# y of batch 2 from rounded parts, the low parts of the mix on VectorE, and TensorE transposes moved

**Profiler page.** One profiled execution on the slowest core, in us unless ns is written; L12 is line 12 of the kernel. 1 busy time (PEld: TensorE's weight loads), 2 busy tenths in 40 slices (PEclk: granted clock), 3 DMA queues, 4 the chain that ended last, 5 costly groups with the idle time before them and its releaser, 6 DMA issues.

```text
span 96.5 us, 1620 instructions
## 1 busy us (share of the span) xinstructions
PE 91.1 (94%) x564; PEld 78.3 (81%) x564; DVE 62.6 (65%) x172; ACT 38.9 (40%) x75; POOL 9.4 (10%) x15
## 2 busy tenths in 40 slices
PE   3999899999999999999999999999999999999960
PEld 2489799984676695699899889989989988999950
DVE  2002429678978791899995988778678754376470
ACT  4002435449496052802940790673277015121010
POOL 0770000000019920000000000000000000000000
PEclk9999999999999999999999999999999999999999
DMA  1999999999999940089966900200020020020006
GB/s 12 306 414 252 399 422 433 420 416 417 401 382 346 402 197 12 0 245 392 301 262 173 375 8 0 109 0 0 0 109 7 0 109 0 0 109 3 0 6 211
DMA packets 4909, 18.45 MB, mean 191 GB/s; under 512 B 676, under 2 KB 932, under 8 KB 3878
## 3 DMA queue, kind: packets, MB, share of 16 engines
q1 hardware_dynamic: 3604, 15.87, 44.3%
q10 hardware_dynamic: 1154, 1.97, 5.5%
q0 software_dynamic: 144, 0.52, 1.3%
HBM read 16.26 MB, written 2.10 MB: 190 GB/s over the span
## 4 chain that ended last, share of the span: by engine, by line
PE 86%; DVE 6%; ACT 4%; issue 1%
PE bank L821 8%; PE bank L823 8%; PE bank L822 8%; PE bank L745 7%; PE bank L695 7%; PE bank L765 5%; PE bank L758 5%; PE bank L678 4%; PE bank L683 4%; PE bank L815 3%; ACT mix1h L363 3%; PE bank L734 3%; DVE mix1l L638 2%; PE bank L761 2%; PE bank L768 2%; PE bank L800 2%
## 5 line engine op out<-in xcount | busy, mean ns | idle before, releaser
L821 PE MATMUL bank<-mix1h,yTh 128*128 128x256 f32 (+1 forms) x52 | 16.3, 313 | 0.0
L823 PE MATMUL bank<-mix1h,yTl 128*128 128x256 f32 (+1 forms) x52 | 16.1, 309 | 0.0
L822 PE MATMUL bank<-mix1l,yTh 128*128 128x256 f32 (+1 forms) x52 | 16.0, 308 | 0.0
L560 DVE TENSOR_TENSOR cond1l<-cond1f,cond1h 128x1024 fp32r<-128x1024 f32 x12 | 14.5, 1222 | 2.2 <-ACT cond1h L343 2.2
L343 ACT CAST cond1h<-cond1f 128x1024 fp32r<-128x1024 f32 x12 | 12.5, 1049 | 0.0
L384 ACT ACTIVATE ex<-lg,top 128x8 f32<-128x8 f32 x8 | 2.4, 302 | 22.4 <-DVE top L496 22.4
L822 PEld LDWEIGHTS bank<-mix1l,yTh 128*128 128x128 f32 x52 | 9.8, 189 | 0.0
L821 PEld LDWEIGHTS bank<-mix1h,yTh 128*128 128x128 f32 x52 | 9.8, 189 | 0.0
L823 PEld LDWEIGHTS bank<-mix1h,yTl 128*128 128x128 f32 x52 | 9.8, 188 | 0.0
L695 PE MATMUL bank<-left,xT 128*128 128x84 f32 x64 | 7.8, 273 | 0.4 <-issue 0.4
L695 PEld LDWEIGHTS bank<-left,xT 128*128 128x128 f32 x64 | 7.5, 192 | 0.5 <-issue 0.5
(11 more groups left out here) (109 smaller groups left out, 181.3 us busy)
## 6 DMA issues: line engine op xcount, KB each, us to landing
cond1f<-cond_dram SPq DMA_DIRECT2D x8, 1024.0 KB, 8.6
xT<-xT_dram SPq DMA_DIRECT2D x4, 512.0 KB, 8.2
xn<-xn_dram SPq DMA_DIRECT2D x4, 512.0 KB, 9.3
out_dram<-out_sb ACTq DMA_DIRECT2D x7, 256.0 KB, 2.0
mix1f<-mix_dram SPq DMA_DIRECT2D x1, 784.0 KB, 13.5
head<-head_dram SPq DMA_DIRECT2D x1, 512.0 KB, 4.6
mix1f<-mix_dram SPq DMA_DIRECT2D x1, 512.0 KB, 14.3
head<-head_dram SPq DMA_DIRECT2D x1, 392.0 KB, 3.8
```

The lines of the kernel that those rows point to most:

```text
L560: TT(cond1l[p][:, ks], cond1f[b % 3][:, ks], cond1h[p][:, ks].bitcast(fp32), ALU.subtract).then_inc(cond1_lo, 1)
L821: mm(ps, yTh[b % 2][:, k], h[:, k], start=k == 0, stop=False, skip_group_check=True)
L822: mm(ps, yTh[b % 2][:, k], l[:, k], start=False, stop=False, skip_group_check=True)
L823: return mm(ps, yTl[b % 2][:, k], h[:, k], start=False, stop=k == K - 1, skip_group_check=True)
```

**Timings so far.**

| | before |
|---|---|
| time, median of 3 runs | 99.56 us (98.61 to 99.68) |
| the profiled execution: its time, its span | 98.61 us, 96.5 us |
| busy in the span: TensorE, VectorE, ScalarE, GpSimd | 91.1, 62.6, 38.9, 9.4 us |
| granted TensorE clock, mean over the span | 1.0 of full speed |
| chain that ended last: TensorE, VectorE, ScalarE | 86, 6, 4% of the span |

**Task.**

```python
def layer0(x):                                  # x: (8, 128, 512) float32
    c = einsum('bti,oi->bto', x, W) + b + 2 * einsum('btr,bro->bto', einsum('bti,bir->btr', x, As[m0]), Bs[m0])
    gates = softmax of the top 2 of c @ Wr.T    # 4 experts of rank 16
    return sum_e gates_e * (c @ A0_e.T) @ B0_e.T * 4

x1 = x + layer0(x)
y = einsum('bsi,boi->bso', x1, weight[m1])      # one 512 x 512 weight a batch
probs = top 2 of softmax(y @ W_gate.T), normalised   # 8 experts of rank 16
delta = sum_e probs_e * (y @ A1_e.T) @ B1_e.T
out = x1 + y @ W_base.T + b_base + delta
```

**Modification.** y of batch 2 is made from rounded parts, as that of batches 1 and 3 to 7 is; its parts are written by ScalarE (`cond_hi(2, ...)`, `x_hi(2)`) and VectorE (`cond_lo(2, ...)`, `x_lo(2)`). All low parts of mix1 are written by VectorE (`mix_low`), in two operations, the first after the gates of batch 0, the second after layer 0's result for batches 4 and 5 has been added. On ScalarE the high parts of mix1 come later than they did. On TensorE the transposes of hw0 for batches 2 to 7 stand between two halves of the plain mix product of batch 0. The transpose of a batch's gated hidden part (`hw_transpose`) stands after the products with `x1l`, no longer ahead of `y_transpose`. On VectorE `route1(1)` comes before `finish(0)`. The DMA waits of `load_cond` follow from `PLAIN`: the load of batch 5 waits for the low parts of batch 2's weight, no longer for its y.

```diff
-    PLAIN = (0, 2)
+    PLAIN = (0,)
...
# GpSimd
-            pool.wait_ge(hw0_ready, 6)
-            for c in range(2):
-                pool.wait_ge(mix1_hi, c + 1)
-                half = slice(c * K // 2 * CA, (c + 1) * K // 2 * CA)
-                TT(mix1l[:, half], mix1f[:, half], mix1h[:, half].bitcast(fp32), ALU.subtract).then_inc(mix1_lo[0], 1)
-            pool.wait_ge(mix1_lo[0], 2)
             pool.wait_ge(hw0T_hi, 3)
             nc.gpsimd.tensor_copy(hw0Tb[0:U0], hw0T[0:U0]).then_inc(hw0Tb_ready, 1)
...
# ScalarE
             exp0(1)
+            cond_hi(2, 0)
+            yT_copy(0)
+            cond_hi(2, 1)
+            hw0T_copy(1)
+            hw0T_copy(2)
+            y_copy(1)
             act.wait_ge(mix1_in[0], 16)
             mix_hi(slice(0, K // 2 * CA))
             mix_hi(slice(K // 2 * CA, K * CA))
-            yT_copy(0)
+            x_hi(2)
             act.wait_ge(mix1_in[1], 16)
             mix_hi(slice(K * CA, K * M1))
-            hw0T_copy(1)
-            hw0T_copy(2)
-            y_copy(1)
             exp1(0)
 
             for b in range(1, NB - 2):
-                if b + 2 in ROUND:
-                    x_hi(b + 2)
-                    cond_hi(b + 2, 0)
+                cond_hi(b + 2, 0)
                 hwT_hi(b - 1)
                 yT_hi_copy(b)
-                if b + 2 in ROUND:
-                    cond_hi(b + 2, 1)
+                x_hi(b + 2)
+                cond_hi(b + 2, 1)
                 y_copy(b + 1)
                 exp1(b)
                 store(b - 1)
...
# VectorE
+            def mix_low(part):
+                cols = slice(0, K * CA) if part == 0 else slice(K * CA, K * M1)
+                dve.wait_ge(mix1_hi, 2 + part)
+                TT(mix1l[:, cols], mix1f[:, cols], mix1h[:, cols].bitcast(fp32), ALU.subtract).then_inc(mix1_lo[part], 1)
+
...
             route0(1)
-            dve.wait_ge(mix1_hi, 3)
-            tail = slice(K * CA, K * M1)
-            TT(mix1l[:, tail], mix1f[:, tail], mix1h[:, tail].bitcast(fp32), ALU.subtract).then_inc(mix1_lo[1], 1)
+            cond_lo(2, 0)
             hw0T_low(1)
             hw0T_low(2)
+            cond_lo(2, 1)
             x1_pair(1)
+            x_lo(2)
             route1(0)
+            mix_low(0)
 
             for b in range(1, NB - 2):
-                if b > 1 and b + 2 in ROUND:
+                if b > 1:
                     cond_lo(b + 2, 0)
                 hwT_lo(b - 1)
                 yT_low(b)
                 if b == 1:
                     x1_pair(2)
-                    if b + 2 in ROUND:
-                        cond_lo(b + 2, 0)
-                if b + 2 in ROUND:
-                    cond_lo(b + 2, 1)
-                    x_lo(b + 2)
+                    mix_low(1)
+                    cond_lo(b + 2, 0)
+                cond_lo(b + 2, 1)
+                x_lo(b + 2)
+                if b == 1:
+                    route1(b)
                 finish(b - 1)
-                route1(b)
+                if b > 1:
+                    route1(b)
                 if b < 3:
                     x1_half(3, b - 1)
...
# TensorE: y_product runs both halves in one call, with the steps of amid after
# the first six products and those of late after the products with x1l
-            def y_product(b, half):
+            def y_product(b, amid=(), late=()):
...
+                for k in range(K // 2):
+                    mm(y_ps[b][:], x1h[p][:, k], cond1l[p][:, k], start=False, stop=False)
+                for step, of in amid:
+                    step(of)
+                pe.wait_ge(x1_lo, n + 1)
+                for k in range(K):
+                    mm(y_ps[b][:], x1l[p][:, k], cond1h[p][:, k], start=False, stop=False)
+                for step, of in late:
+                    step(of)
+                pe.wait_ge(cond1_lo, 2 * n + 2)
...
-            def mix_plain(b, part):
+            def mix_plain(b, part, ks=range(K)):
                 ps = (outA_ps, outB_ps)[part][b % 2]
-                for k in range(K):
+                for k in ks:
...
-            y_product(1, 0)
-            y_transpose(0)
-            y_product(1, 1)
+            y_product(1, amid=[(y_transpose, 0)])
+            pe.wait_ge(yTf_ready, 1)
+            pe.wait_ge(mix1_in[0], 16)
+            mix_plain(0, 0, range(0, 2))
             hw0_transpose(1)
             hw0_transpose(2)
-            pe.wait_ge(yTf_ready, 1)
-            pe.wait_ge(mix1_in[0], 16)
-            mix_plain(0, 0).then_inc(q1_done, 1)
+            mix_plain(0, 0, range(2, 4)).then_inc(q1_done, 1)
...
             for b in range(1, NB - 2):
-                if b + 1 in PLAIN:
-                    y_plain(b + 1, 0)
-                else:
-                    y_product(b + 1, 0)
-                hw_transpose(b - 1)
-                y_transpose(b)
-                if b + 1 in PLAIN:
-                    y_plain(b + 1, 1)
-                else:
-                    y_product(b + 1, 1)
+                y_product(b + 1, amid=[(y_transpose, b)], late=[(hw_transpose, b - 1)])
                 add_delta0(b - 1)
                 low_rank(b - 1)
                 if b == 1:
                     delta0_half(3, 0)
-                    pe.wait_ge(mix1_lo[0], 2)
+                    pe.wait_ge(mix1_lo[0], 1)
                     pe.wait_ge(mix1_lo[1], 1)
...
-            y_product(NB - 1, 0)
-            hw_transpose(NB - 3)
-            y_transpose(NB - 2)
-            y_product(NB - 1, 1)
+            y_product(NB - 1, amid=[(y_transpose, NB - 2)], late=[(hw_transpose, NB - 3)])
```

More of the change, by code:

```diff
@@ L747, in y_plain @@
                     last.then_inc(y_done, 1)
-            def y_product(b, half):
+            def y_product(b, amid=(), late=()):
                 n = NTH[b]
                 p = n % 2
[L752 to L756, removed]
-                    for k in range(K):
[L758 to L761, removed]
-                else:
[L763 to L769, removed]
+                if b >= 2:
+                    pe.wait_ge(y_ready, b)
+                pe.wait_ge(x1_hi, n + 1)
+                pe.wait_ge(cond1_hi, 2 * n + 2)
+                for k in range(K):
+                    mm(y_ps[b][:], x1h[p][:, k], cond1h[p][:, k], start=k == 0, stop=False)
+                pe.wait_ge(cond1_lo, 2 * n + 1)
+                for k in range(K // 2):
[3 more added lines that the diff above has]
+                pe.wait_ge(x1_lo, n + 1)
+                for k in range(K):
+                    mm(y_ps[b][:], x1l[p][:, k], cond1h[p][:, k], start=False, stop=False)
+                for step, of in late:
+                    step(of)
+                pe.wait_ge(cond1_lo, 2 * n + 2)
+                for k in range(K // 2, K):
+                    last = mm(y_ps[b][:], x1h[p][:, k], cond1l[p][:, k], start=False, stop=k == K - 1)
+                last.then_inc(y_done, 1)
             def hw_transpose(b):
```

**Predicted.** The prediction took TensorE as the bound where the change acts (busy 12.88 of 13.16 us). Losses of 1.4 + 1.0 + 0.5 = +2.9 us, taken as +2.4 for overlapping waits, gave 102.0 us, range 99.7 to 103.7.

**Outcome.** The edit cost 3.8% of the run time.

| | before | after |
|---|---|---|
| time, median | 99.47 us (98.61 to 99.68) | 103.06 us (102.31 to 103.60) |
| ratio, 95% interval | | 1.038 [1.033, 1.043] |
| profiled execution: its time, its span | 98.61, 96.5 us | 102.66, 100.6 us |
| busy: TensorE, VectorE, ScalarE, GpSimd | 91.1, 62.6, 38.9, 9.4 us | 93.1, 66.0, 40.7, 4.7 us |
| chain that ended last: TensorE, VectorE, DMA | 86, 6, under 1% of the span | 46, 18, 17% of the span |

The spans differ by 4.1 us, but the first y product of rounded parts (batch 1) already starts 0.6 us later in the second trace, in a stretch that the change leaves alone. From that product to the end the traces show 71.66 and 75.17 us: 3.5 us, close to the 3.6 us between the medians. So what follows counts from there, unless it says otherwise.

What follows compares the result with a forecast made beforehand.

Steps and rivals of the forecast that it cites:

- VectorE late for the first rounded mix product: Before the first rounded mix product: it starts near 43.1 us, not 41.72, so TensorE ends up 1.4 us later despite its gains.
- The sum behind it: VectorE before both low parts of the mix are ready: 9.20 + 5.0 - 1.9 makes 12.3 us, plus some 2 us of waits.
- A backlog in batch 2: Batch 2: store and ScalarE's conversions come late behind finish, hw1Tl of batch 1 about 1 us late for its low-rank product.
- Late gate transposes: After batch 2: they hold back yTh and yTl by roughly 0.1 us in each of four batches, 0.5 us.
- What TensorE gains: TensorE, y of batch 2 and first mix product: 0.7 us and about 0.7 us go, sum of gains 1.4 us.
- 0.7 us for the rounded y: TensorE, y of batch 2: plain takes 3.44 us, rounded twelve products 2.76, so 0.7 us goes.
- 0.7 for hw0's transposes inside the first mix product: TensorE, first mix product: the 0.23 us wait and the bubble before the transposes go, about 0.7 us.
- The total, +2.4 us: Whole kernel: the sum of +2.9 us taken as +2.4, giving 102.0 us; slower by over 1% 0.75.
- the discount: Whole kernel: the sum of +2.9 us was cut to +2.4 since the predicted waits may overlap.
- The three losses: First rounded mix product 1.4 us, backlog in batch 2 1.0, late gate transposes 0.5; sum +2.9 us.
- The other side: Before the first rounded mix product: VectorE's waits shrink, TensorE's 1.4 us stay, 98.3 us; faster by over 1% 0.12.

**Why the prediction was right, and where it fell short.**

**The outcome and its main cause.** The kernel went from 99.47 to 103.06 us, 1.038 [1.033, 1.043]. The main cause is the rounded y of batch 2, whose parts have to be made early. Its low parts put 3.3 us of work on VectorE (1.22, 1.35 and 0.69 us in the trace), ahead of the mix's low parts (1.78 and 1.21 us), for which TensorE's first rounded mix product waits. From the y product of batch 1 to that mix product the trace shows 16.88 us before and 18.49 after. With the order of finish (VectorE's last two additions for a batch) and of the later gate transposes put back, that stretch stayed at 18.70 us in the trace and the ratio at 1.036 [1.027, 1.045] (102.03 us). With y of batch 2 plain as well, and batch 0's gate transpose back between its halves, it took 16.78 us and the whole kernel 98.93, no slower than before (1.001 [0.998, 1.005]).

This last run took ScalarE's parts for batch 2 away too, with ScalarE's wait for that batch's weight, and moved one transpose. So the rounded y as a whole is shown to be the cause, and VectorE's share in it is read from the traces. VectorE's low parts of hw0 stand ahead of its work for batch 2, but for the first 1.22 us, which fall into idle time. They begin 6.48 us after the first y product in the kernel after, and 6.10 us after it in the run with y of batch 2 plain; from there to the mix product it is 12.01 and 10.68 us. So of the 1.7 us between these two kernels about 0.4 is lost ahead of that point, with ScalarE's wait, and 1.3 behind it, where VectorE has the added work; in both kernels the product starts 0.1 us after VectorE's last low part. The low parts of hw0 in the kernel after, then in that run:

```profile
31.91 1.03 DVE L546 TENSOR_TENSOR hw0T<-bank,hw0T 64x512 fp32r<-64x512 f32 x2 [1.62 <-ACT hw0T L353]
...
31.03 1.04 DVE L543 TENSOR_TENSOR hw0T<-bank,hw0T 64x512 fp32r<-64x512 f32 x2 [2.38 <-ACT hw0T L353]
```

**VectorE late for the first rounded mix product, 1.4 us: right.** The trace gives 1.6. The sum behind it (about 12.3 us of work and 2 of waits on VectorE) meets 11.99 us busy in the 14.67 us from the gates of batches 2 to 7 to the last low part. Among the waits, 2.7 us, is one that the prediction did not name: that for batch 2's weight, through ScalarE and TensorE (see what TensorE gains).

**A backlog in batch 2, 1.0 us, from the store behind finish: right.** The step from the first to the second rounded mix product grew by 1.17 us (8.52 to 9.69). The chain after shows it link by link: finish, the store's issue, ScalarE's conversion behind it, VectorE's cond1l, its hw1Tl, and the low-rank product.

```profile
48.51 0.41 DVE out_sb L594
48.92 0.34 DVE out_sb L597
...
49.28 0.38 ACTq L386
...
49.76 1.06 ACT cond1h L337
...
50.84 1.23 DVE cond1l L555
52.06 0.21 DVE hw1Tl L585
...
52.32 0.39 PE bank L805
```

With finish put ahead of the gates alone, the step fell from 9.69 to 8.64 us and the kernel took 101.56 us, a ratio of 1.024 [1.015, 1.032]. The conversion and cond1l have nothing to do with the store; they stand behind it only because each engine takes its instructions in order. The Trainium skill (TensorE: Matmul & The Clock Gate, Architectural detail: the array is 16× 32×32, not 1× 128×128) calls the queues of ScalarE and VectorE strict FIFO; this chain agrees.

**Late gate transposes, 0.5 us: right in kind, somewhat small.** The transposes of the gated hidden parts stand later in the y product. The step from batch to batch grew from 8.07 to 8.25 us in four batches, 0.7 us; with those transposes alone put back it was 8.06 to 8.08 us. The kernel then took 101.91 us; its ratio of 1.026 [1.015, 1.037] overlaps the 1.038 [1.033, 1.043] of the whole change, so it is the step that shows it. The path is the one forecast: in batch 3 VectorE's yTl ends at 61.71 us and the mix product starts at 61.76, while with the transposes put back yTl ends at 60.57 and the product, at 61.66, does not wait for it.

**What TensorE gains, 1.4 us: mis-sized.** The prediction took 0.7 us for the rounded y and 0.7 for hw0's transposes inside the first mix product. The rounded y gains 0.6: from its start to the second product of layer 0's delta behind it TensorE takes 3.51 us (36.40 to 39.91), the plain one took 4.09 (36.08 to 40.17). The transposes gain less: the y product of batch 2 came only 0.27 us sooner after that of batch 1 (10.97 us against 11.24). The step missed the landing of batch 2's weight: ScalarE, with its conversion now first in line, idles for it, and the copy of batch 0's y behind it, which the mix product needs, goes late.

```profile
27.65 1.05 ACT L337 CAST cond1h<-cond1f 128x1024 fp32r<-128x1024 f32 x1 [0.79 <-DMA cond1f<-cond_dram]
28.61 0.58 ACT L373 COPY warm<-bank 128x512 f32<-128x512 f32 x1
```

With batch 2 plain the same split gave 10.58 us, the full 0.66. It bought nothing there either, since VectorE then set the start of the mix product.

The landing also paces this stretch. In the four traces with this order on ScalarE and no subtraction on GpSimd (the kernel after, and those with finish, the transposes or both put back) the first rounded mix product starts 16.27 us after this conversion in each, but 18.25 to 18.70 us after the first y product. From the start of the span the mix product is 2.2 us late (43.92 against 41.72), not 1.6. No run here moved the landing alone.

**The total, +2.4 us: the step that failed was the discount.** The three losses (1.4, 1.0 and 0.5 us) summed to 2.9 us, and were cut because the waits might overlap. They do not: each stands between different TensorE products, and from the first y product on the trace shows 3.5 us (1.6 + 1.2 + 0.7). 103.06 us lies inside the range of 99.7 to 103.7, 1.1 us above the forecast of 102.0. The other side, 98.3 us with VectorE's waits shrinking until the low parts come in time, did not happen: VectorE was busy for 7.21 of the last 7.52 us.

**What to carry to other kernels.**

Before an engine is relieved of a cheap sum (0.7 us of TensorE here), list in order what the helper engine must finish before the next product: if the new work (3.3 us) stands ahead of something that TensorE waits for, the helper becomes the bound, whatever its share of the span (66%). An issue or a conversion that waits for data holds back all behind it on its engine, so a reordering that adds no work (finish, and with it the store, behind the gates) can cost 1 us. Waits in series at different products add up; do not discount them against each other without a reason.

**What was unexpected of the hardware.**

VectorE and GpSimd did not run side by side when both subtracted or compared operands in SBUF. A VectorE comparison of 64 elements took 2.34 us instead of 0.22 beside a GpSimd subtraction of 2.39 us, and x1l 2.11 instead of 0.69; an addition with one operand in PSUM kept its time. The kernel before shows the same: its VectorE subtraction of 1024 columns took 2.36 us beside GpSimd's, and the same one takes 1.21 us in the kernel after, where GpSimd is idle. So giving the low parts of the mix to GpSimd made the changed kernel no faster (ratios to before of 1.047 and 1.045 against 1.038), though in the second of these runs a later landing of batch 2's weight cost time as well. The Trainium skill (SBUF — State Buffer, SBUF: two separate sides) describes the port pair of the two engines as an exclusive lock held for a whole instruction, which a VectorE operation with two SBUF inputs needs against a GpSimd operation that reads SBUF; the traces agree, down to the operation from PSUM that was spared.
